# Between two graph layers: one node pass per tile in place of two

## What was changed

`nodes_between` takes one pass of 55 ticks over the 50 tiles, in which a tile is in up to six places of a software pipeline (`c`, `c - 1`, ..., `c - 5`). ScalarE copies the tile's sums to `raw`, TensorE transposes them to node rows, VectorE inverts 8 columns and multiplies, TensorE transposes the mean back and contracts it with Wo in two blocks of 128. Row statistics are finished tile by tile, with a square root of one column on ScalarE. The mean is taken off ahead of the ReLU, and 1/deviation, a positive factor, is put on after the projection, together with the node's factor. The second projection leaves out blocks of its weights that are zero, for which features are put in the order of their axes on the host. The two operations on the edges' destinations (`places.work_out`) go from the stage's start to its end.

```diff
 def nodes_between(nc, a, K, acc, y_table, skip_table):
...
-        N = NodePass(nc, ctx, "mid", K, x_sb, w_sb, WID)
-        ps_r = N.ps_m
-        ps_o = N.ps_t
+        ps_t = [psum(f"t{s}") for s in range(2)]
+        ps_o = [psum(f"o{s}") for s in range(2)]
+        ps_u, ps_v, ps_y, ps_s = (psum(n) for n in ("u", "v", "y", "s"))
...
+        def ticks(eng, tick):
+            for c in range(LAG + 3):
+                tick(c, c % 2)
+            with eng.Fori((LAG + 3) // 2, T // 2 - 1) as i:
+                for s in range(2):
+                    tick(2 * i + s, s)
+            for c in range(T - 2, T + LAG):
+                tick(c, c % 2)
...
-            places.work_out(v, CONV_TILES)
-            def invert(j):
-                v.reciprocal(acc[0:HEADS, 0, bass.ds(j * P, P)], acc[0:HEADS, 0, bass.ds(j * P, P)]).then_inc(s_recip, 1)
-            def normalise(j, s):
-                v.wait_ge(s_spread, j + 1)
-                v.tensor_tensor(mean_v[:, s, :, :], acc[:, :, bass.ds(j * P, P)],
-                                ps_r[s][:, 0:AGG0 * P].rearrange("p (k n) -> p k n", n=P),
-                                ALU.mult).then_inc(s_mean, 1)
-            def add(j, s):
-                row = x_sb[:, bass.ds(j, 1), :].rearrange("p a f -> p (a f)")
-                v.wait_ge(s_out, j + 1)
-                v.tensor_tensor(row, row, ps_o[s][:, :, :].rearrange("p a b -> p (a b)"), ALU.add).then_inc(s_added, 1)
...
-            N.statistics(v, step)
-            def both(i):
-                for s in range(2):
-                    j = 2 * i + s
-                    row = x_sb[:, bass.ds(j, 1), :].rearrange("p a f -> p (a f)")
-                    v.wait_ge(N.s_prod[s], i + 1)
-                    v.wait_ge(s_stored[s], 32 * i)
-                    v.tensor_scalar(y_sb[:, s, :], N.ps_m[s][:, 0:EMBED], nv[:, bass.ds(j, 1)], None,
-                                    ALU.mult).then_inc(s_y, 1)
-                    v.wait_ge(s_y, j + 1)
-                    v.scalar_tensor_tensor(out=row, in0=N.ps_m[s][:, EMBED:WID], scalar=nv[:, bass.ds(j, 1)],
-                                           in1=row, op0=ALU.mult, op1=ALU.add).then_inc(N.s_taken[s], 1)
-            rounds(v, h, both)
...
+            def invert(m, s):
+                v.wait_ge(s_rawT, m + 1)
+                v.reciprocal(inverse[:, s, :], ps_t[s][:, 0:HEADS]).then_inc(s_inv, 1)
+            def normalise(m, s):
+                v.wait_ge(s_inv, m + 1)
+                if has(m - 2):
+                    v.wait_ge(s_meanT, m - 1)
+                v.tensor_tensor(mean[:, s, :].rearrange("p (h d) -> p h d", d=HDIM),
+                                ps_t[s][:, HEADS:MSG].rearrange("p (h d) -> p h d", d=HDIM),
+                                inverse[:, s, :].unsqueeze(2).to_broadcast([P, HEADS, HDIM]), ALU.mult).then_inc(s_mean, 1)
+            def add(m, s):
+                v.wait_ge(s_out, m + 1)
+                v.tensor_tensor(row(m), row(m), ps_o[s][:, 0:EMBED], ALU.add).then_inc(s_added, 1)
+            def row_stats(m, s):
+                wait_then(v, s_added, m + 1, s_turn)
+                v.bn_stats(stats[:, s, :], row(m)).then_inc(s_stat, 1)
+            def combine(m, s):
+                wait_then(v, s_stat, m + 1, s_turn)
+                v.bn_aggr(moments[:, s, :], stats[:, s, :]).then_inc(s_moment, 1)
+            def spread(m, s):
+                v.wait_ge(s_moment, m + 1)
+                if has(m - 2):
+                    v.wait_ge(s_h, m - 1)
+                v.tensor_scalar(minus[:, s, :], moments[:, s, 0:1], -1.0, None, ALU.mult)
+                v.tensor_scalar(root[:, s, :], moments[:, s, 1:2], EPS, None, ALU.add).then_inc(s_minus, 1)
+            def gains(m, s):
+                v.wait_ge(s_root, m + 1)
+                v.reciprocal(gain[:, bass.ds(m, 1)], root[:, s, :]).then_inc(s_gain, 1)
+            def node_gain(m, s):
+                v.wait_ge(s_gain, 2 * m + 1)
+                v.tensor_tensor(gain[:, bass.ds(m, 1)], gain[:, bass.ds(m, 1)], nv[:, bass.ds(m, 1)], ALU.mult).then_inc(s_gain, 1)
+            def keep(m, s):
+                v.wait_ge(s_prod, m + 1)
+                v.wait_ge(s_gain, 2 * m + 2)
+                v.scalar_tensor_tensor(out=row(m), in0=ps_s[:, 0:EMBED], scalar=gain[:, bass.ds(m, 1)], in1=row(m),
+                                       op0=ALU.mult, op1=ALU.add).then_inc(s_res, 1)
+            def tick(c, s):
+                if has(c):
+                    invert(c, s)
+                if has(c - 3):
+                    gains(c - 3, 1 - s)
+                if has(c):
+                    normalise(c, s)
+                if has(c - 3):
+                    node_gain(c - 3, 1 - s)
+                if has(c - 2):
+                    add(c - 2, s)
+                if has(c - 5):
+                    keep(c - 5, 1 - s)
+                if has(c - 2):
+                    row_stats(c - 2, s)
+                    combine(c - 2, s)
+                    spread(c - 2, s)
...
+            places.work_out(v, CONV_TILES)
...
-            N.scalar(act)
+            def fetch(m, s):
+                if has(m - 2):
+                    act.wait_ge(s_rawT, m - 1)
+                act.activation(raw[0:ROWS, s, :, :], acc[0:ROWS, :, bass.ds(m * P, P)], ACT.Copy).then_inc(s_raw, 1)
+            def copy_mean(m, s):
+                act.wait_ge(s_meanT, m + 1)
+                if has(m - 2):
+                    act.wait_ge(s_out, m - 1)
+                act.activation(meanT[:, s, :, :].rearrange("p a b -> p (a b)"), ps_u[:, 0:EMBED],
+                               ACT.Copy).then_inc(s_kept, 1)
+            def spread(m, s):
+                act.wait_ge(s_minus, m + 1)
+                act.activation(root[:, s, :], root[:, s, :], ACT.Sqrt).then_inc(s_root, 1)
+            def rectify(m, s):
+                if has(m - 2):
+                    act.wait_ge(s_turned, m - 1)
+                act.activation(h[:, s, :], x_sb[:, bass.ds(m, 1), :].rearrange("p a f -> p (a f)"), ACT.Relu,
+                               bias=minus[:, s, :]).then_inc(s_h, 1)
+            def copy_turned(m, s):
+                act.wait_ge(s_turned, m + 1)
+                if has(m - 2):
+                    act.wait_ge(s_prod, m - 1)
+                act.activation(hT[:, s, :, :].rearrange("p a b -> p (a b)"), ps_v[:, 0:EMBED],
+                               ACT.Copy).then_inc(s_copied, 1)
+            def take(m, s):
+                act.wait_ge(s_prod, m + 1)
+                act.wait_ge(s_gain, 2 * m + 2)
+                if has(m - 2):
+                    act.wait_ge(s_stored[s], 16 * (m - s))
+                act.activation(y_sb[:, s, :], ps_y[:, 0:EMBED], ACT.Copy, scale=gain[:, bass.ds(m, 1)]).then_inc(s_y, 1)
+            def tick(c, s):
+                if has(c + 1):
+                    fetch(c + 1, 1 - s)
+                if has(c - 3):
+                    rectify(c - 3, 1 - s)
+                if has(c - 1):
+                    copy_mean(c - 1, 1 - s)
+                if has(c - 4):
+                    copy_turned(c - 4, s)
+                if has(c - 5):
+                    take(c - 5, 1 - s)
+                if has(c - 2):
+                    spread(c - 2, s)
+            fetch(0, 0)
+            ticks(act, tick)
...
-                for k in range(AGG0):
-                    mm = pe.matmul(ps_r[s][:, k * P:(k + 1) * P], K.place[:, k, :],
-                                   acc[:, 0, bass.ds(j * P, P)], start=True, stop=True)
-                mm.then_inc(s_spread, 1)
...
+            def turn_raw(m, s):
+                pe.wait_ge(s_raw, m + 1)
+                if has(m - 2):
+                    wait_then(pe, s_mean, m - 1, K.turn_pe)
                 for k in range(AGG0):
-                    mm = pe.matmul(ps_r[s][:, k * P:(k + 1) * P], K.place[:, k, :],
-                                   acc[:, 0, bass.ds(j * P, P)], start=True, stop=True)
-                mm.then_inc(s_spread, 1)
-            def out(j, s):
-                pe.wait_ge(s_mean, j + 1)
-                for k in range(AGG0):
-                    mm = pe.matmul(ps_o[s][:, :, :].rearrange("p a b -> p (a b)"), mean_v[:, s, k, :], wo[:, k, :],
-                                   start=k == 0, stop=k == AGG0 - 1)
+                    mm = pe.transpose(ps_t[s][:, k * ROWS:(k + 1) * ROWS], raw[0:ROWS, s, k, :], K.ident[0:ROWS, 0:ROWS])
+                mm.then_inc(s_rawT, 1)
+            def turn_mean(m, s):
+                pe.wait_ge(s_mean, m + 1)
+                if has(m - 1):
+                    wait_then(pe, s_kept, m, K.turn_pe)
+                for k in range(2):
+                    mm = pe.transpose(ps_u[:, k * P:(k + 1) * P], mean[:, s, k * P:(k + 1) * P], K.ident[:, :])
+                mm.then_inc(s_meanT, 1)
+            def attend(m, s):
+                pe.wait_ge(s_kept, m + 1)
+                if has(m - 2):
+                    pe.wait_ge(s_added, m - 1)
+                for k in range(2):
```

(203 more changed lines are left out.)

## The program it belongs to

```python
agg = segment_sum(p * ve, dst) ; attn_out = (agg / s[dst]) @ Wo.T + bo     # 8 heads of 32
x = x + attn_out
h = jnp.maximum(_layernorm(x), 0.0)          # (x - mean) / sqrt(var + eps)
y0 = h[:, :64] @ lin1_w0 / 8 ; y1 = einsum('nuc,uv->nvc', h[:, 64:].reshape(-1, 64, 3), lin1_w1) / 8
s0 = h[:, :64] @ sc_w0 / 8 ;   s1 = einsum('nuc,uv->nvc', h[:, 64:].reshape(-1, 64, 3), sc_w1) / 8
# second layer: messages from y[src], summed at dst; x + node_vec * (sin(pi/8) * s + cos(pi/8) * lin2(agg))
```

## Where the time went without the edit

| | us |
|---|---|
| time, median of 3 runs (lowest, highest) | 2721.63 (2721.03, 2721.78) |
| time of the profiled execution | 2722.61 |
| span of the profiled execution | 2720.8 |
| TensorE matmul busy, over the span | 2269.9 (83%) |
| VectorE busy, over the span | 2081.0 (76%) |
| ScalarE busy, over the span | 1444.5 (53%) |
| first pass's first full tiles, from the timeline | at 1322 |
| end of the second pass's matmuls | about 1533 |

### Profiler output for the unedited kernel

The page is one execution under the profiler, slowest core; times in us unless marked ns, Lnnn a source line. Parts: engine busy times, 40 slices in busy tenths (PEclk is TensorE's granted clock), DMA queues, the critical chain, the costliest instruction groups (busy, mean ns, idle before and its releaser), DMA issues. The chain is left out here.

```text
span 2720.8 us, 57407 instructions
## 1 busy us (share of the span) xinstructions
PE 2269.9 (83%) x13240; PEld 1622.4 (60%) x13240; DVE 2081.0 (76%) x3676; ACT 1444.5 (53%) x5146; POOL 1623.1 (60%) x1673
## 2 busy tenths in 40 slices
PE   1995787887877877877699699999999999999989
PEld 1653444444444444444584377777777777777768
DVE  5337888888888888887594588888888888888842
ACT  1324444444444444443004577777777777777756
POOL 0007777777777777774400277777777777777720
PEclk9997888888888888888799899999999999999989
DMA  5337888877787877874303333333333333333352
GB/s 166 141 137 233 240 240 237 239 231 238 232 236 232 237 232 231 240 228 142 126 0 112 128 108 107 107 107 107 108 106 107 107 106 107 107 108 106 106 166 75
DMA packets 244639, 430.00 MB, mean 158 GB/s; under 512 B 74066, under 2 KB 156754, under 8 KB 244470
## 3 DMA queue, kind: packets, MB, share of 16 engines
q0 software_dynamic: 106496, 327.26, 40.9%
q1 hardware_dynamic: 138102, 102.28, 12.3%
HBM read 388.98 MB, written 40.39 MB: 158 GB/s over the span
## 5 line engine op out<-in xcount | busy, mean ns | idle before, releaser
L1382 POOL DMA_INDIRECT y_c<-y_table,idx_c x832 | 808.4, 972 | 456.6 <-issue 246.7
L552 POOL DMA_INDIRECT kv_f<-kv_table,idx_f x832 | 786.7, 946 | 476.5 <-issue 264.8
L749 PE MATMUL ps_p_f<-msg_f,sel_f 128*64 128x264 f32 x1664 | 468.1, 560 | 206.5 <-DVE msg_f L606 206.5
L1483 ACT ACTIVATE turns_c<-y_c,ea_c 128x64 f32<-128x64 f32 x1664 | 420.0, 334 | 205.1 <-DMA y_c<-y_table,idx_c 205.0
L1549 PE MATMUL ps_c_c<-sel_c,msg_c 128*128 128x144 f32 x1664 | 413.9, 330 | 93.6 <-DVE msg_c L1438 93.4
L749 PEld LDWEIGHTS ps_p_f<-msg_f,sel_f 128*64 128x64 f32 x1664 | 252.6, 202 | 387.1 <-DVE msg_f L606 220.8
L1553 PEld LDWEIGHTS ps_c_c<-sel_c,msg_c 128*128 128x128 f32 x3328 | 447.9, 192 | 0.0
L1553 PE MATMUL ps_c_c<-sel_c,msg_c 128*128 128x36 f32 x3328 | 443.1, 258 | 0.0
L1549 PEld LDWEIGHTS ps_c_c<-sel_c,msg_c 128*128 128x128 f32 x1664 | 252.3, 192 | 175.4 <-issue 167.3
L718 PE MATMUL ps_q_f<-qw_f,selT_f 64*128 64x256 f32 x1664 | 239.4, 407 | 26.3 <-DVE attn_sum L566 19.0
L685 ACT ACTIVATE part_sums_f<-ps_p_f 128x264 f32<-128x264 f32 x104 | 40.6, 390 | 412.9 <-PE ps_p_f L749 412.9
(11 more groups left out here) (125 smaller groups left out, 3077.6 us busy)
## 6 DMA issues: line engine op xcount, KB each, us to landing
rows_f<-dst_rows SPq DMA_DIRECT2D x208, 64.0 KB
qw_f<-q_table SPq DMA_DIRECT2D x208, 64.0 KB
kv_f<-kv_table,idx_f POOLq DMA_INDIRECT x832
y_c<-y_table,idx_c POOLq DMA_INDIRECT x832
x_sb<-in_x SPq DMA_DIRECT2D x10, 1280.0 KB, 13.4
kv_table<-o_sb SPq DMA_DIRECT2D x50, 256.0 KB, 2.0
q_table<-o_sb SPq DMA_DIRECT2D x50, 128.0 KB, 1.9
y_table<-y_sb SPq DMA_DIRECT2D x50, 128.0 KB, 1.7
```

Of the source, the lines that this page charges most:

```text
L552: gp.indirect_dma_start(kv[:, r, t, :], None, kv_table, bass.IndirectOffsetOnAxis(ap=idx[:, r, t:t + 1].bitcast(U32), axis=0)).then_inc(S. ...
L749: mm = pe.matmul(ps_p[h * SPAN:(h + 1) * SPAN, 0:MSG], sel[:, u, h * HALF + t, :], msg[:, u, h * HALF + t, :], start=t == 0, stop=t == HAL ...
L1382: gp.indirect_dma_start(y[:, m, t, :], None, y_table, bass.IndirectOffsetOnAxis(ap=idx[:, m // 2, q:q + 1].bitcast(U32), axis=0)).then_inc ...
L1483: ins = act.activation(turns[:, r % 2, t, k, :], y[:, r, t, (1 + k) * MUL:(2 + k) * MUL], ACT.Copy, scale=ea[:, bass.ds(g * TS + t, 1), k: ...
```

## On the chip

The kernel now needs 1.7% less time.

The kernel takes 2676.6 us after the change (median of 4 runs, 2674.59 to 2678.89), against 2721.7 before. The ratio is 0.9826, interval 0.9813 to 0.9839: 45 us less.

What follows compares the result with a forecast made beforehand. Three nearly even engines with hand-overs were taken to bound the stage at 3.3 us a tick: 53 ticks, 175 us, plus about 2 for destinations, against 211 before, gain 34 us, giving 2688 us, range 2666 to 2710.

Steps and rivals of the forecast that it cites:

- TensorE, 3.1 us a tick predicted: Single pass between the layers: Wo 0.97, second projection about 1.2 and seven transposes 0.9 sum to 3.1 us a tick.
- VectorE, 3.1 us a tick predicted: Single pass: row passes 1.8 us, six small operations 1.0, with waits on its own results about 3.1 a tick.
- ScalarE, under 3.2 us predicted: Single pass: five passes of at most 0.6 us and a square root, under 3.2 us a tick.
- A tick of 3.3 us, above each engine's own work because of the hand-overs: Single pass: three nearly even engines hand over at each step with one or two buffers, so 3.3 us a tick.
- 53 ticks, with the first two under the wait for x: Single pass: some 53 ticks count, the first two lying under the wait for x, 175 us.
- About 2 us for the destinations' operations in the tail: End of the stage: the operations on the edges' destinations, now in the tail, add about 2 us.
- 34 us gained: Stage between the layers: 211 us before less 177 after, 34 us gained by the program.
- The way to a slower kernel, single banks and a tick of 4.4 us: Single banks for transposes and two products serialise the engines: stage 235 us, program 2746 us; chance of slower 0.08.

## Looking back

### Why the prediction was right in its sum, and where its terms were off

The forecast was 2688 us with a range of 2666 to 2710; the kernel took 2676.6. The main cause of the gain is that the two passes now overlap, on a TensorE that has less to do: one round of the single pass, a tick, takes 2.93 us, where a tile took 2.14 us in the first pass and 1.98 in the second. Each of the two is needed.

- The overlap: with all the reduced work kept and only the pass cut in two, the kernel took 2749.8 us, 71 us above the changed kernel by the ratios (60 of them in this stage) and slower than the kernel before. A part of that loss is a granted clock of 0.90 to 0.96 in its first pass, and a better order of steps in that pass was not tried; by an estimate from VectorE's busy time the two passes would still take at least 3.5 us a tile together.
- The reduced work: with the zero blocks multiplied again in the single pass the kernel took 2697.34 us, about 20 us more. By the distances of its starts, TensorE's work was 3.9 us a tile in the old passes together and is 2.4 now. So by estimate the overlap without any reduced work would have gained no more than some 18 us of the 213 that the old passes took; this was not run.

In the old two passes leaving the zero blocks out gave 4 us, because the buffers of y, freed by stores, were the next limit at 1.88 us a tile.

That the sum came within 12 us is in part luck. The forecast tick was 0.37 us too long, 20 us over the 53 ticks counted, and 11 us of stalls in the filling, which had no term, took half of that back.

- **TensorE, 3.1 us a tick predicted.** The term was too large: it works 2.4. The prediction took 0.3 us for a contraction of 128 columns, from three of them that lasted 0.93 us with the latency of the last, and 0.13 for a transpose. By the starts of successive instructions the four contractions take 0.89 and the seven transposes 0.67.
- **VectorE, 3.1 us a tick predicted.** It is busy 38.87 us in 17 ticks, 2.3 us. Row operations were sized well at 0.42 to 0.48; six small ones, estimated at 1.0, take 0.15 to 0.2 each, 1.0 in sum. By their lengths the operations sum to 2.7 us, close to the 2.8 forecast, but in the trace one often starts before the record of the one ahead has ended (one starts at 1402.85 us and lasts 0.48, the next starts at 1403.25), so the engine is busy for less. The 0.3 added for waits on its own results came on top.
- **ScalarE, under 3.2 us predicted.** It held: 34.57 us in 17 ticks are 2.0.
- **A tick of 3.3 us, above each engine's own work because of the hand-overs.** The mechanism was right and the sizes off: the tick is 2.93 us, and the busiest engine's work is 2.4, so the hand-overs cost 0.5 where the forecast gave them 0.1 to 0.2. One chain goes from a product over VectorE's statistics and ScalarE's root to ScalarE's copy of the next sums. With that copy moved ahead of the root the tick fell to 2.72 us and the time by 10 us.
- **53 ticks, with the first two under the wait for x.** This failed: filling takes longer. The first product is added at 1343.5, some 22 us after the first tiles of x are ready at 1321, where the count had allowed three to four ticks, 10 to 13 us. VectorE's product of 1/deviation and the node's factor, one column by one column, took 4.49, 3.38 and 3.39 us while GpSimd was adding the bias. With that product in the form that takes its second operand as a scalar per row, the first product was added 12 us after x was ready, and the time fell by 11 us. The forecast gave GpSimd's additions no cost.
- **About 2 us for the destinations' operations in the tail.** They take 0.58 and 1.03 us there, but cost at most 0.4: from the last addition to the residual to the clearing of `conv_sum`, which opens the next stage, it is 6.4 us, against 6.1 before without them.
- **34 us gained.** The steady part gave more than forecast and the filling gave some back: where the forecast had 211 us before and 177 after, the two old passes took 213.2 and the single one 162.6. With x ready 2.9 us sooner, which had no term, the stage gained 53.1 us. Of these 7.5 were lost outside, which the forecast left as it was: 4.0 ahead of the stage and in the convolution, within the scatter between executions, and 3.5 in the last stage.
- **The way to a slower kernel, single banks and a tick of 4.4 us.** It did not come. In the emptying of the pipeline, with little else to do, the products follow each other 1.8 to 2.1 us apart, and that stays below the tick of 2.93. In small the danger is there: with ScalarE's copy of the sums moved ahead, TensorE waited 14 times in 33 ticks, 4.7 us in sum, for the bank of the mean's transposes to be emptied.

### What to carry to other kernels

Before making two passes one, sum each engine's work over both: the single pass can't be shorter than the largest sum, so saved work makes the room that the overlap uses. Within either form saved work pays only as far as the next limit: measure that limit before counting busy time as a gain. Size pipelined instructions by the distance of their starts, not by the length of a group that ends in latency. When stages overlap, look for what else runs during the filling: a one-column operation can cost as much as a whole piece of another engine's work.

### What the runs showed of the hardware that was not expected

VectorE's product of two one-column operands in SBUF took 4.49, 3.38 and 3.39 us instead of 0.15 while GpSimd was in an addition of 5.6 us, and each ended with the GpSimd instruction. The Trainium skill, SBUF — State Buffer, "Who interferes with whom", says that a VectorE instruction with two SBUF inputs contends with a GpSimd instruction that reads SBUF, that the ports the two engines share are locked exclusively, and that the order of issue decides who is blocked. The trace agrees: each of the three products began during a GpSimd addition and ended with it, 3.4 to 4.5 us later, though its operands are one column. With the second operand as a per-row scalar the same product took 0.20 to 0.22 us and was not held up once; VectorE's additions with one operand from PSUM kept their 0.41 us during the same GpSimd instructions.

The first matmul of the last stage was followed by 2.84 us in which TensorE stood still with nothing in the trace to release it. All four kernels with the single pass have this gap, 2.8 to 4.1 us, and neither of the two with the old stage has it. It is most of the 3.5 us by which the last stage became longer. Its cause was not tested.
